# A last layer apart from the loop, its norms batch by batch, and rotated expert turns

### What does this kernel compute?

```python
x = x + xattn(_layernorm(x), ctx)
# four layers, h = _layernorm(x) at the start
for i in range(4):
    ...
    h = layer_norm(h + vec @ W_o[i], ln1_g[i], ln1_b[i])
    ff = relu(h @ W_ff1[i] + b_ff1[i]) @ W_ff2[i] + b_ff2[i]
    h = layer_norm(ff, ln2_g[i], ln2_b[i])
x = x + h
# experts, inputs = _layernorm(x)
gate_logits = inputs @ gate_kernel                  # 256 x 8
weights, selected = top_k(gate_logits, 2)
weights = softmax(weights)
y = (silu(rows @ w0[e]) * (rows @ w1[e])) @ wo[e]   # F = 2048, rows sorted by expert e
x = x + sum over the two experts of weight * y
```

### Which lines change?

The loop runs three layers, and the fourth is the same code written out behind it. Its end leaves out the three unused splits and does for each batch, as soon as that batch's feed-forward product is there, the layer's norm, the residual and the norm of the experts' input. The second norm's bias is added to the residual beforehand, and small set-up work is moved ahead of the norms. The first expert's weights are loaded as their buffers fall free, the last three of the twelve from the point where the last product of the first feed-forward matrix is done, and the layout of the buffers is changed. The transposed rows are copied by ScalarE instead of VectorE and the logits made batch by batch; the ranks are released ahead of the counts, and the gates are worked out after the table of turns.

In a turn the gather has the 0/1 matrix as weights and 256 columns of tokens as the moving side, in two column strips at once; its result is then turned by two transposes with a ScalarE copy before and after. The first group of products for turn i+1 is made inside turn i, between `turned(1)` and `down(1)`; it is made once ahead of the loop, and also in the last turn, where nobody uses it.

```diff
+        if final:
+            return
         unit(18)
         ln_root(act, m, i * 2 + 4, 0)
         unit(19)
...
+
+    with act.Fori(0, L - 1) as i:
+        layer(i)
+    layer(L - 1, final=True)
 
 
@@ -926,7 +933,34 @@
         ln_apply(dve, m, m.h_tok[:, b, :], m.x_res[:, b, :], b).then_inc(m.h_ready, 1)
     dve.wait_ge(m.uv_in, 16)
     split_lo(dve, m, S_LAYER + 2)
-    with dve.Fori(0, L) as i:
+
+    def last_norms(own):
+        dve.wait_ge(m.consts_in, 48)
+        for s in range(P // SLOTS):
+            own.done(dve.tensor_scalar(m.slot_at[:, s * SLOTS:(s + 1) * SLOTS], m.iota[:, 0:SLOTS], 1.0, None, ALU.add))
+        own.done(dve.tensor_tensor(m.lower[:], m.iota[:, 0:E].unsqueeze(1).to_broadcast([P, E + 1, E]),
+                                   m.iota[:, 0:E + 1].unsqueeze(2).to_broadcast([P, E + 1, E]), ALU.is_lt))
+        own.done(dve.memset(m.gate_of[:, :, 0:1], 0.0))
+        dve.tensor_tensor(m.y_lo[:], m.x_res[:, 0, :], m.x_res[:, 0, :], ALU.subtract).then_inc(m.y_lo_done, 1)
+        dve.wait_ge(m.pickT_done, 1)
+        for b in range(B):
+            own.done(dve.tensor_tensor(m.x_res[:, b, :], m.x_res[:, b, :], m.rows[:, ROW_B2, :], ALU.add))
+        for b in range(B):
+            dve.wait_ge(m.ff2_mm, (L - 1) * B + b + 1)
+            src = m.s_tok[:, b, :]
+            own.done(dve.tensor_tensor(src, m.bank[FF2_BANKS[b]][:], m.rows[:, ROW_BF, :], ALU.add))
+            own.wait()
+            ln_scale(dve, m, own, src, b, 2 * L + 2 + b, lambda: dve.scalar_tensor_tensor(
+                src, src, m.mean_var[:, b, 0:1], m.rows[:, ROW_G2, :], ALU.subtract, ALU.mult), turn=0)
+            own.wait()
+            own.done(dve.scalar_tensor_tensor(m.x_res[:, b, :], src, m.rstd[:, b:b + 1], m.x_res[:, b, :], ALU.mult,
+                                              ALU.add))
+            own.wait()
+            ln_scale(dve, m, own, m.x_res[:, b, :], b, 2 * L + 2 + b, turn=1)
+            own.wait()
+            ln_apply(dve, m, m.xn_tok[:, b, :], m.x_res[:, b, :], b).then_inc(m.xn2_ready, 1)
+
...
@@ -1056,6 +1090,9 @@
                               hi.bitcast(F32), ALU.subtract).then_inc(m.ff_lo_done, 1)
             if p in FF2_UNIT_AT:
                 unit(U_FF2 + FF2_UNIT_AT.index(p))
+        if final:
+            last_norms(own)
+            return
         unit(18)
...
         assert own.n == own.per, own.n
-    dve.wait_ge(m.h_ready, (L + 1) * B)
-    for b in range(B):
-        dve.tensor_tensor(m.x_res[:, b, :], m.x_res[:, b, :], m.h_tok[:, b, :], ALU.add).then_inc(m.x2_done, 1)
+
+    with dve.Fori(0, L - 1) as i:
+        layer(i)
+    layer(L - 1, final=True)
 
...
@@ -1374,13 +1412,13 @@
         sp.dma_start(m.piece[k].rearrange("p k n -> p (k n)"), m.dram["w_stream"][L * LU + k]).then_inc(
             m.piece_loaded[k], 16)
 
+    sp.wait_ge(m.ff1_mm, L * FF1_OUTS)
+    for k in range(3 * RING, EU):
+        first_expert(k)
     for k in range(RING):
-        wait_unit(sp, m.lo_done, S_MOE + k)
+        sp.wait_ge(*unit_used(m, LU - RING + k, L - 1))
         first_expert(RING + 2 * k)
         first_expert(RING + 2 * k + 1)
-    sp.wait_ge(m.x2_done, B)
-    for k in range(3 * RING, EU):
-        first_expert(k)
     n = turns(sp, m)
     sp.wait_ge(m.table_ready, 1)
...
@@ -1398,19 +1436,23 @@
 
 
 def act_moe(act, m):
-    for t in range(B):
-        ln_root(act, m, 2 * L + 3, t)
-    act.wait_ge(m.xn2_ready, B)
-    act.activation(m.y_hi[:], m.xn_tok[:, 0, :], ACT.Copy, scale=0.0).then_inc(m.y_hi_done, 1)
-    act.activation(m.pick_T[:].rearrange("p b t -> p (b t)"), m.xn_tok[:, 0, 0:B * P], ACT.Copy, scale=0.0).then_inc(
+    act.wait_ge(m.ff1_mm, L * FF1_OUTS)
+    act.activation(m.y_hi[:], m.x_res[:, 0, :], ACT.Copy, scale=0.0).then_inc(m.y_hi_done, 1)
+    act.activation(m.pick_T[:].rearrange("p b t -> p (b t)"), m.x_res[:, 0, 0:B * P], ACT.Copy, scale=0.0).then_inc(
         m.pickT_done, 1)
+    for b in range(B):
+        ln_root(act, m, 2 * L + 2 + b, b, 0)
+        ln_root(act, m, 2 * L + 2 + b, b, 1)
+        act.wait_ge(m.xn2_mm, b + 1)
+        act.activation(m.xn_T[:, :, b * P:(b + 1) * P], by_block(m.bank[2 + b]), ACT.Copy).then_inc(m.xn2_T, 1)
     act.wait_ge(m.gap_done, 1)
     act.activation(m.gap_exp[:], m.gap[:], ACT.Exp).then_inc(m.gap_exp_done, 1)
 
     def gathered(i):
         act.wait_ge(m.gather_mm, i + 1)
-        act.activation(m.xg[:].rearrange("p k t -> p (k t)"), m.bank[XG_BANK][:, 0:KT * SLOTS], ACT.Copy).then_inc(
-            m.xg_done, 1)
+        act.activation(m.xg_tok[:], m.bank[XG_BANK][:, 0:XG_COLS], ACT.Copy).then_inc(m.xg_tok_done, 1)
+        act.wait_ge(m.xgT_mm, i + 1)
+        act.activation(m.xg[:], m.bank[XG_BANK][:, XG_COLS:2 * XG_COLS], ACT.Copy).then_inc(m.xg_done, 1)
 
     gathered(0)
     with act.Fori(0, turns(act, m)) as i:
...
-    do(dve.tensor_copy(m.logits[:].rearrange("p b e -> p (b e)"), m.bank[2][:, 0:B * E]))
+    logits = m.bank[4][:, 0:B * E].rearrange("p (b e) -> p b e", b=B)
...
-    dve.wait_ge(m.gap_exp_done, 1)
-    do(dve.tensor_scalar(m.gap_sum[:], m.gap_exp[:], 1.0, None, ALU.add))
-    do(dve.reciprocal(m.weight1[:], m.gap_sum[:]))
-    do(dve.tensor_tensor(m.weight2[:], m.gap_exp[:], m.weight1[:], ALU.mult))
-    do(dve.tensor_tensor(m.weighted1[:], m.chosen1[:], over_experts(m.weight1), ALU.mult))
-    do(dve.tensor_tensor(m.candidate[:], m.chosen2[:], over_experts(m.weight2), ALU.mult))
-    do(dve.tensor_tensor(m.gates[:], m.weighted1[:], m.candidate[:], ALU.add))
...
     build(lambda b: m.position[:, b, 0:1])
 
-    count = m.bank[3][:, B * E:B * E + E]
+    dve.wait_ge(m.count_mm, 1)
+    count = m.bank[5][:, 0:E]
     do(dve.tensor_scalar(m.over[:], count, float(SLOTS), None, ALU.is_gt))
     for more in range(2, B * P // SLOTS):
         do(dve.scalar_tensor_tensor(m.over[:], count, float(more * SLOTS), m.over[:], ALU.is_gt, ALU.add))
@@ -1510,6 +1530,13 @@
     do(dve.tensor_reduce(m.reached_sum[:], m.reached[:, :, 0:E], X_AXIS, ALU.add))
     dve.tensor_scalar(m.expert_of[:], m.reached_sum[:], -1.0, None, ALU.add).then_inc(m.table_ready, 1)
     do(dve.tensor_tensor(m.belongs[:], m.reached[:, :, 0:E], m.reached[:, :, 1:E + 1], ALU.subtract))
+    dve.wait_ge(m.gap_exp_done, 1)
+    do(dve.tensor_scalar(m.gap_sum[:], m.gap_exp[:], 1.0, None, ALU.add))
+    do(dve.reciprocal(m.weight1[:], m.gap_sum[:]))
+    do(dve.tensor_tensor(m.weight2[:], m.gap_exp[:], m.weight1[:], ALU.mult))
+    do(dve.tensor_tensor(m.weighted1[:], m.chosen1[:], over_experts(m.weight1), ALU.mult))
+    do(dve.tensor_tensor(m.candidate[:], m.chosen2[:], over_experts(m.weight2), ALU.mult))
+    do(dve.tensor_tensor(m.gates[:], m.weighted1[:], m.candidate[:], ALU.add))
...
@@ -1536,10 +1563,10 @@
             dve.tensor_tensor(m.hidden[:, h, :], m.bank[2 * h + 1][:], m.silu[:, h, :], ALU.mult).then_inc(
                 m.hidden_done, 1)
 
-        add_up(i)
         hidden(0)
         dve.wait_ge(m.pickT_mm, i + 1)
         build(lambda b: m.slot_of[:, b, bass.ds(i + 1, 1)])
+        add_up(i)
         hidden(1)
         dve.wait_ge(m.y_hi_done, i + 2)
         dve.tensor_tensor(m.y_lo[:], m.bank[Y_BANK][:], m.y_hi[:].bitcast(F32), ALU.subtract).then_inc(m.y_lo_done, 1)
@@ -1547,15 +1574,14 @@
 
 
 def pe_moe(pe, m):
+    pe.wait_ge(m.gate_in, 16)
     for b in range(B):
         pe.wait_ge(m.xn2_ready, b + 1)
-        pe_transpose4(pe, m, m.bank[b], [m.xn_tok[:, b, k * P:(k + 1) * P] for k in range(KT)], m.ident[:]).then_inc(
+        pe_transpose4(pe, m, m.bank[2 + b], [m.xn_tok[:, b, k * P:(k + 1) * P] for k in range(KT)], m.ident[:]).then_inc(
             m.xn2_mm, 1)
-    pe.wait_ge(m.gate_in, 16)
-    pe.wait_ge(m.xn2_T, B)
-    for b in range(B):
+        pe.wait_ge(m.xn2_T, b + 1)
         for k in range(KT):
-            last = pe.matmul(m.bank[2][:, b * E:(b + 1) * E], m.xn_T[:, k, b * P:(b + 1) * P], m.gate_sb[:, k, :],
+            last = pe.matmul(m.bank[4][:, b * E:(b + 1) * E], m.xn_T[:, k, b * P:(b + 1) * P], m.gate_sb[:, k, :],
                              start=k == 0, stop=k == KT - 1)
     last.then_inc(m.logit_mm, 1)
 
@@ -1563,18 +1589,30 @@
     pe.wait_ge(m.routed_done, 1)
     pe.matmul(m.bank[3][:, 0:E], m.earlier[:], m.routed[:, 0, :], start=True, stop=True)
     pe.matmul(m.bank[3][:, E:2 * E], m.earlier[:], m.routed[:, 1, :], start=True, stop=False)
-    pe.matmul(m.bank[3][:, E:2 * E], m.ones[:], m.routed[:, 0, :], start=False, stop=True)
+    pe.matmul(m.bank[3][:, E:2 * E], m.ones[:], m.routed[:, 0, :], start=False, stop=True).then_inc(m.rank_mm, 1)
     for b in range(B):
-        last = pe.matmul(m.bank[3][:, 2 * E:3 * E], m.ones[:], m.routed[:, b, :], start=b == 0, stop=b == B - 1)
-    last.then_inc(m.rank_mm, 1)
+        last = pe.matmul(m.bank[5][:, 0:E], m.ones[:], m.routed[:, b, :], start=b == 0, stop=b == B - 1)
+    last.then_inc(m.count_mm, 1)
 
     def gather(i):
         pe.wait_ge(m.pick_done, i + 1)
-        for k in range(KT):
-            for b in range(B):
```

(128 more changed lines are left out.)

1 line of the change is left out of this document (removed).

### Where does the old version spend its time?

How to read it: one execution, slowest core, us unless ns; L and a number is a source line. 1 busy time by engine, 2 the same in 40 slices (tenths; PEclk the granted TensorE clock), 3 DMA queues, 4 the chain that set the end, 5 groups by cost and what they waited for, 6 DMA issues and landing times.

```text
span 1238.8 us, 19079 instructions
## 1 busy us (share of the span) xinstructions
PE 1154.4 (93%) x7356; PEld 807.4 (65%) x7357; DVE 648.5 (52%) x1150; ACT 535.2 (43%) x895; POOL 46.8 (4%) x14
## 2 busy tenths in 40 slices
PE   4999899999989999999999999995899999999998
PEld 4876687866769887978797889784443333334333
DVE  4307961059748878887888788877311111111111
ACT  4213672225858754864586458652111121111121
POOL 2210002200040000000000000000000000000000
PEclk9999999999999999999999999998699999999999
DMA  7000020000046235624652454347105409939995
GB/s 311 6 1 1 2 104 34 1 1 2 35 171 247 81 141 206 227 102 136 212 202 102 163 220 168 122 148 302 71 0 235 171 0 408 404 153 424 422 423 221
DMA packets 28664, 197.51 MB, mean 159 GB/s; under 512 B 3664, under 2 KB 4176, under 8 KB 4944
## 3 DMA queue, kind: packets, MB, share of 16 engines
q1 hardware_dynamic: 28624, 196.95, 41.0%
HBM read 196.42 MB, written 0.52 MB: 159 GB/s over the span
## 4 chain that ended last, share of the span: by engine, by line
PE 80%; DVE 10%; ACT 5%; issue 4%; DVEq 0%; DMA 0%; ACTq 0%
PE bank L1607 15%; PE bank L79 13%; PE bank L81 13%; PE bank L80 13%; PE bank L1626 8%; PE bank L583 5%; PE bank L608 3%; ACT w_hi L88 3%; PE bank L1575 2%; PE bank L1154 2%; DVE w_lo L97 2%; PE bank L631 2%; DVE s_own L514 2%; DVE raw L514 1%; PE bank L1179 1%
## 5 line engine op out<-in xcount | busy, mean ns | idle before, releaser
L97 DVE TENSOR_TENSOR w_lo<-raw,w_hi 128x2048 fp32r<-128x2048 f32 x74 | 170.6, 2306 | 32.7 <-ACT w_hi L88 32.5
L88 ACT ACTIVATE w_hi<-raw 128x2048 fp32r<-128x2048 f32 x78 | 148.9, 1919 | 41.1 <-PE bank L81 40.7
L1607 PE MATMUL bank<-piece,xg 128*64 128x512 f32 x520 | 142.4, 599 | 0.0
L79 PE MATMUL bank<-hT_hi,w_hi 128*128 128x256 f32 x384 | 109.3, 285 | 5.5 <-DVE hT_lo L937 5.5
L81 PE MATMUL bank<-hT_hi,w_lo 128*128 128x256 f32 x384 | 108.6, 283 | 0.0
L80 PE MATMUL bank<-hT_lo,w_hi 128*128 128x256 f32 x384 | 108.6, 283 | 0.0
L1626 PE MATMUL bank<-piece,hidden_T 128*64 128x512 f32 x416 | 95.0, 597 | 10.1 <-ACT hidden_T L1424 10.1
L1607 PE MATMUL bank<-raw,xg 128*64 128x512 f32 x312 | 97.5, 614 | 0.7 <-ACT xg L1412 0.7
L540 DVE COPY v_all<-bank 128x512 f32<-128x512 f32 x32 | 22.1, 692 | 126.3 <-PE bank L81 126.3
L1536 DVE TENSOR_TENSOR hidden<-bank,silu 128x512 f32<-128x512 f32 x26 | 18.0, 692 | 121.7 <-PE bank L1607 121.7
L1545 DVE TENSOR_TENSOR y_lo<-bank,y_hi 128x512 fp32r<-128x512 f32 x13 | 9.0, 692 | 136.0 <-ACT y_hi L1435 136.0
(11 more groups left out here) (238 smaller groups left out, 2381.5 us busy)
## 6 DMA issues: line engine op xcount, KB each, us to landing
raw<-w_stream SPq DMA_DIRECT2D x96, 1024.0 KB, 4.8
piece<-w_stream SPq DMA_DIRECT2D x72, 1024.0 KB, 10.1
raw<-ctx_t SPq DMA_DIRECT2D x8, 1024.0 KB, 7.0
rows<-layer_rows SPq DMA_DIRECT2D x4, 1280.0 KB, 6.6
raw<-w_cross SPq DMA_DIRECT2D x4, 1024.0 KB, 6.2
v_all<-mask SPq DMA_DIRECT2D x1, 1024.0 KB, 6.9
x_res<-x SPq DMA_DIRECT2D x1, 512.0 KB, 3.5
out<-x_res SPq DMA_DIRECT2D x1, 512.0 KB, 2.8
```

The source lines that it names most:

```text
L79: pe.matmul(out, w_hi, m_hi, start=first, stop=False)
L88: act.activation(dst[:].rearrange("p k n -> p (k n)"), m.raw[:, s % RING, :], ACT.Copy).then_inc(m.hi_done[s % RING], 1)
L97: eng.tensor_tensor(l_[:].rearrange("p k n -> p (k n)"), m.raw[:, s % RING, :], h[:].rearrange("p k n -> p (k n)").bitcast(F32), ALU.subtr ...
L1607: last = pe.matmul(m.bank[group][strip(s), :], m.xg[:, k, :], m.piece[2 * group + s][:, k, :], start=k == 0, stop=k == KT - 1, tile_positi ...
```

### How fast was the old version?

| | |
|---|---|
| median of 3 runs | 1240.96 us (1240.55 to 1243.2) |
| the profiled execution: time, span | 1240.64 us, 1238.8 us |
| TensorE matmul busy | 1154.4 us, 93% |
| VectorE busy | 648.5 us, 52% |
| ScalarE busy | 535.2 us, 43% |
| TensorE's part of the chain that ended last | 80% |
| granted TensorE clock in 40 slices of 31 us | 0.9 or more of full speed, but for slices 28 and 29 (0.8 and 0.6) |
| DMA | 197.51 MB, queue 1 busy 41.0% of 16 engines' span |

### What happened to the run time?

The kernel now needs 1.7% less time.

The kernel takes 1220.29 us (median of 4 runs, 1219.56 to 1221.37) where the kernel before takes 1242.08 us beside it (1240.55 to 1243.49): ratio 0.9826, 95% interval 0.9808 to 0.9843, 21.8 us less. In a later comparison it took 1218.77 us against 1243.2 us, ratio 0.9808 (0.9784 to 0.9831).

The account below looks back on a forecast made before the run. Bounded by the bridge, where TensorE waits for VectorE, and 13 expert turns that TensorE fills: 1241.0 - 8.1 (bridge) - 14.7 (turns) + 1.8 (loads 1, last layer's code 0.8) = 1220.0 us, range 1213 to 1227.

Parts of the forecast that it names:

- the bridge: Last feed-forward product to first expert matmul: 8.1 us less, from batch 1 ready 4.6 us earlier, logits, ranks, copy and gather.
- the turns: 13 expert turns of 26.80 us: 1.4 us less each, 18.2 over 13, minus 3.5 for rotation, net 14.7 us.
- the product made once more than needed: Expert turns: rotation runs the first product 14 times instead of 13, costing 3.5 us.
- the loads: Weight loads of the last four experts, 1101.8 to 1223 us: 1 us taken off for the last expert's first pieces.
- the last layer's code: Last layer as straight code instead of looped: 0.8 us taken off the gain.
- the start of batch 0's norms: Bridge: VectorE starts batch 0 from about 846.8, after the last split and the moved set-up work.
- about 6.7 us of VectorE a batch: Bridge: VectorE's work per batch, counted from about 846.8, so batch 1 is ready near 860.2.
- logits, ranks, copy and gather: Bridge after batch 1: half the logits already done 1.8, ranks 0.9, logits copy 0.2, gather with its turn perhaps 0.6 us.
- the first pieces of the last expert: Loads near the end: would land some 2 us before their new, earlier use; 1 us taken off there.
- the 30.3 us: Loads of the last four experts, without a pause from 1101.8 until 1223: about 30.3 us each against a 25.4 us turn.
- the 25.4 forecast: Length in us of the new expert turn, set against loads of about 30.3 us each.
- the worst case: Unlooped last layer, some 230 us, starves TensorE's instructions by 23 us; loads stall 3 us more: 1244 us; slower has 0.03.

### Why was the prediction right in the time, and where its terms were wrong?

The time was forecast as 1220.0 us and measured as 1220.29 us. The direction and the two causes were right, but that the time fits to 0.3 us is luck: three terms of the sum were mis-sized and a fourth was charged for nothing. Measured against their forecasts, the bridge gave 1.7 us more and the turns 5.8 us more, net of the product made once more than needed, while the loads cost some 6 us more and the last layer's code 0.8 us less.

The main cause is the shorter turn. TensorE fills it, and it fell from 26.80 to 24.96 us, 13 times, 23.9 us in all. A product made once more than needed takes 3.4 us of that and the loads about 7, which leaves 13. Put into the kernel before by themselves, the new turns took it from 1240.7 to 1227.1 us, 13.6 us less. The other part is the bridge between the last layer and the first expert product: with the turns of before put back, the kernel took 1230.9 us, so the bridge is worth 9.8 us. The two together are 23.4 us, beside 21.8 and 24.4 us for the whole change in its two comparisons.

**The bridge, forecast at 8.1 us, gave 9.8.** The interval of that comparison, 7.8 to 12.0 us, still holds the forecast; the traces do not: from the end of the last layer's first batch to the first expert product there are 25.4 us instead of 35.4, 10.0 us less, in both traces of the changed kernel. The step that failed is the start of batch 0's norms, put at 846.8 us because VectorE was thought to have a weight split (the work of line 97) from 841.87 us and the moved set-up work still to do. This is that split in the kernel before (start us, us, then the instruction and the idle time before it), and the set-up work's last row in a second traced execution of the changed kernel, whose clock does not fall in the four layers' feed-forward blocks:

```profile
841.87 2.29 DVE L97 TENSOR_TENSOR w_lo<-raw,w_hi 128x2048 fp32r<-128x2048 f32 x1 [2.65 <-ACT w_hi L88]
```

```profile
839.56 1.28 DVE L947 TENSOR_TENSOR x_res<-x_res,rows 128x512 f32<-128x512 f32 x2
...
844.74 0.69 DVE L951 TENSOR_TENSOR s_tok<-bank,rows 128x512 f32<-128x512 f32 x1 [3.89 <-PE bank L81]
```

The split was one of the three that nobody used, and the change had removed it; the page after counts 71 of them instead of 74. The set-up work was over by 840.8, VectorE stood idle for 3.9 us, and batch 0 began when its product ended. The forecast of about 6.7 us of VectorE a batch held (844.74 to 851.40). Batch 1 was ready at 857.98 instead of 864.82, 6.8 us earlier and not 4.6. From there to the first product the path is 12.2 us instead of 15.9, 3.7 us less, where logits, ranks, copy and gather had been put at 3.5. One of these came by another way than forecast: the counts (0.85 us) still stand between the ranks and the gather on TensorE, but VectorE now makes the 0/1 matrix meanwhile.

**The turn, forecast at 1.4 us less, gave 1.84.** Three kernels take it apart. With neither rotation nor the wide gather, only the scatter moved behind the second group and the residual added later, a turn took 26.50 us, 0.30 less than before; this had been put at nothing. With the wide gather it took 25.81, another 0.69 where 0.66 was forecast. With rotation, the first group of products of a turn made inside the turn before, it took 24.96, another 0.85 where 0.76 was. The product that rotation makes once more than needed was forecast at 3.5 us and is 3.43.

**The loads, forecast to cost 1 us, cost about 7.** The step that failed is that the first pieces of the last expert would land 2 us ahead of their use. They landed 4.8 us behind it, and another expert's 0.7: 5.5 us of waits, and 1.7 us more in which the product behind the longer wait ran at a lower clock. The forecast had spaced the last four experts by the 30.3 us that each took when the queue was never empty. But rotation also changed when buffers fall free: between the release of the group that is made ahead and that of the next now lie `down(1)` and `up(1)`, 6.9 us, and two loads of 1 MB take about 5 us at 422 GB/s. This is the issue of the first three of these loads with rotation and, in the kernel without it, of the same three (start us, us, what):

```profile
1075.53 7.17 SPq L1431 DMA_DIRECT2D raw<-w_stream  x3
```

```profile
1085.00 3.74 SPq L1431 DMA_DIRECT2D raw<-w_stream  x3
```

With rotation the DMA engines moved 134 GB/s for the first 2.5 us, 377 GB/s in the 20 us after, and 213 at 1104, instead of 422; that is 1.7 + 2.1 + 0.5 us behind a full queue, and the later experts never caught up. The new turns in the kernel before show the same pauses (264 GB/s from 1085 to 1090 us, 354 to 390 from 1100 to 1115); without rotation the engines moved 421 GB/s from 1087 to 1107 us. Over the whole way from 1075.5 us to the landing of the last expert's first pieces at 1177.05 the mean is 401 GB/s, 5 us behind 422. The first 1.7 us are the start of any such stretch, and the 30.3 us (415 GB/s) hold them too. So the pauses are some 3.4 of the 6.8 us between "2 us ahead" and "4.8 us behind". The turns were also 0.44 us shorter than the 25.4 forecast, which over the four turns up to there is another 1.8 by estimate; no run parts these shares or the rest.

With half the bytes per load and all else the same, the kernel took 1209.8 us, and the stretch from the first product to the end shrank by 7.3 us.

The Trainium skill, "DMA: Bandwidth & Descriptors", section "Specifications", gives 435 GB/s as the ceiling of the fabric; the 422 to 424 GB/s of the stretches without a pause agree with a limit there. They are above the about 358 GB/s that it gives as the limit of the memory for one core, half of what a stack of it delivers; this program runs on one core alone, and the measurement decides.

So rotation, which by the turn alone is worth 13 x 0.85 - 3.4 = 7.6 us, ends at nothing that the intervals of some 3 us can tell: without it the kernel took 1219.1 us, with it 1220.3 and 1218.8 us. The waits took 5.5 of the 7.6 and the clock 1.7. The kernel without rotation already waits 0.8 us for its loads, once.

**The last layer written out, charged with 0.8 us and in the worst case 23 us, shows no cost of its own.** In the second traced execution of the changed kernel, the one without the falls, the last layer's first batch left TensorE at 844.74 us; in the looped kernel before, at 845.26. The worst case had also taken this layer as 230 us long; it is about 121. What is not shown is whether it makes the clock fall more often. Each fall in a layer costs 1.6 us, and ten of them stand in the six traces of kernels with the last layer written out, none in the two traces of kernels with all four in the loop. Six of the ten are in layers that are still in the loop, and other executions of the kernel before may have them too: on one chip they took 1239.7 to 1245.98 us, with a mean granted clock of 0.984 in the shortest and 0.977 in the longest.

The earlier loads of the first expert were not tried by themselves. TensorE waits for them in neither kernel; whether the old order would have been late for the earlier first product stays open. That the late landing comes from the spacing of the releases is read from the DMA rates of the traces, three with rotation and one without; no run changed the order of the loads by itself.

### What carries over to other kernels?

When a stretch is full on TensorE and nearly full on the DMA engines, add up both before moving work ahead: a product made earlier needs its weights earlier and changes the rhythm in which buffers fall free, and the last consecutive loads show first. Work that is made once more than needed has to be paid out of what is left after that. And before a busy engine's row is put on a new path, look up whose row it is: here it was work that the change took away.

### What did the runs show of the hardware?

The granted clock of TensorE can fall behind a short pause, and not in every execution of a program. Once in each layer, ahead of the feed-forward block, TensorE waits 1.75 to 1.76 us for VectorE. This is the end of that pause in the last layer, in the first profiled execution of the changed kernel, and the 4 us behind it:

```profile
804.39 0.50 PE L79 MATMUL bank<-w_hi,hT_hi 128*128 128x512 f32 x1 [1.76 <-DVE hT_lo L1076]
```

```profile
805.00:809.00 4.00, 4.00 (x12) 3.13 (x11) 2.95 (x10) 0.20 (x1) 0.00 (x0) 0.57 0.62 246
```

There it is 0.57, mostly the lower level of 1.2 GHz, with TensorE busy for all 4 us; it is 0.57 at 559 to 563 and at 682 to 686 us as well, behind the same pause. In the second profiled execution of the same program the pauses are there, 1.75 us each, but all three stretches are at 1.00, the full 2.4 GHz, and the last layer's first batch is done at 844.74 instead of 848.50 us. From one pause to the next it is 122.9 us with a fall between and 121.3 without. So 3.8 us between two traces can come from this alone; the first reading of the bridge (6.8 us, from a trace with the falls against one without) was short by just that. Of the 32 such pauses in the eight traces 10 have a fall behind them; what decides which is open. Behind a pause of 2.78 us, at 353 to 356 us, the clock falls in all eight.

Behind the longer wait for weights the clock fell in each of the three traces that have it. In the second execution TensorE stood idle for 4.80 us for the last expert's weights, the clock was 0.50 from 1173 to 1179 us, and the product behind it took 6.14 us instead of 3.58. The Trainium skill, "TensorE: Matmul & The Clock Gate", section "HAM oscillation — how this bites in real kernels", describes such a wait for a load with a slow product behind it, and this case's trace agrees. So such a wait for a load costs more than its length: 5.5 us of waits cost 7.3 us in the first execution.
